# Three 16-DMA block spreads rewritten as four DRAM writes and one read; one normalisation moved between engines

## The chip, the cores and the metric

One core of one Trainium2 chip runs the whole kernel. The metric is the device time of one execution in microseconds, median of the runs. A profiled execution of the kernel before gives the rows below.

## What is computed

Four conditional layers are applied to x of shape (2, 1024, 256) in float32, each with a residual. `language_ids`, `type_label`, `subject_id` and `indices` are one number for each of the two sequences and choose the weights.

```python
# layer 0: adapter, then a layer norm over the 256 features
h = relu(x @ W1[id] + b1[id])
y = x + h @ W2[id] + b2[id]
x = x + (y - mean(y)) * rsqrt(var(y) + 1e-5) * gamma[id] + beta[id]
# layer 1: two gated feed-forwards, mixed by a gate that reads the first token of the sequence
e = (gelu(x @ Wi0[id]) * (x @ Wi1[id])) @ Wo[id]
s = (gelu(x @ sWi0) * (x @ sWi1)) @ sWo
w = softmax(relu(concat(e[:, 0], s[:, 0]) @ g0) @ g1)
x = x + e * w[0] + s * w[1]
# layer 2: one linear map; layer 3: feed-forward of 1024 with erf gelu
x = x + x @ W[id].T + b[id]
h = gelu(x @ W1 + b1)
x = x + concat(h @ W2 + b2, h @ We[id] + be[id])
```

## The kernel before

The 2048 tokens are cut into four chunks of 512 (`NC`, `T`); a sequence is two chunks. Activations lie with the features on the partitions: `xs[:, c, k]` is 128 features by 512 tokens, `k` one of two halves. Each weight and each activation is split into an upper half (FP32R) and the rest, and `product3` makes each product of three matmuls of 128x128 by 512 columns (lines 422 to 424).

**The main loop.** Chunk 0 goes through layer 1 in 16 steps `s` (eight of the expert, eight of the shared net). In a step TensorE does 12 matmuls up (`l1_up`) and, two steps behind, 6 down (`l1_dn`). ScalarE makes the GELU of the first half (line 749) and, later, the upper half of the product (753); VectorE makes the product itself (913) and its lower half (921). There are two PSUM pairs, so `l1_up(s)` waits until the product of step `s - 2` is done (line 537). Chunk 1 follows in 16 steps, and at its step 5 the gate of the first sequence is made: VectorE works out its input and four products with g0 between its own steps (lines 940 to 952), then TensorE sums them (`gate_hidden`, line 602).

**Layer 0** of chunk 0 runs ahead of all that. Layer 0 of chunks 1 to 3 is woven into the steps of chunk 0 by tables: for each engine a `WOVEN` table (for VectorE also `WOVEN_FIRST`) names the parts that follow in step `s`. VectorE's `WOVEN_FIRST` parts stand behind the product (913), its `WOVEN` parts behind the lower half (921); ScalarE's stand behind the upper half (753). The order on each engine is thus written out by hand, and each engine runs its list in order. `NF` is 8, so `NF + 5` is step 13.

The layer norm of chunks 1 to 3 works with tokens on the partitions, in `z[:, c]`, 128 tokens by four tiles of 256 features. After the sums and the statistics come, for each of these chunks:

- `l0_deviation` on ScalarE: a square root into `sd`;
- `l0_normalize` on VectorE (line 834): one reciprocal, then four instructions of 128x256 on `z` (line 839);
- `l0_flip_blocks` on VectorE (line 850): two transposes in blocks of 32x32 (line 858) from `z[:, c]` into `blocks`, which is the place of `z[:, 0]`. All chunks use this one buffer, so the flip of chunk 2 or 3 waits until the blocks of the chunk before have been read;
- `spread_blocks` on SyncE (line 225): the blocks must still be moved between the four groups of 32 partitions. Sixteen DMAs of 32 KB, each 32 partitions by 1 KB, go from `blocks` to `turned[c]`, which is the place of `z[:, c]`;
- `l0_finish` on VectorE (line 862): multiplies by gamma and adds to `xs` (line 869). For chunk 3 it stands behind the lower half of step 0 of chunk 1, and waits for the spread there.

SyncE's queue holds the weight loads as well: `spread_blocks(1)` stands between two pieces of the shared net, `spread_blocks(2)` after the layer-2 weights, and `spread_blocks(3)` after the third piece of layer 3. GpSimd makes the lower halves of weight pieces (line 344), then the halves of chunk 1's layer-0 result (lines 326 and 329) and of the layer-2 weights, and waits with layer 3's until `l0_finish(3)` is done.

**The start.** TensorE begins with matmuls on a zero tile (`keep_busy`, line 440, tile `warm`, set by VectorE) until the first operands have landed.

Of the kernel before, what the change touches and what calls it, by code (L numbers as in the profile page):

```python
# [27 lines left out]
F32 = mybir.dt.float32  # L28
F32R = mybir.dt.float32r
ALU = mybir.AluOpType  # L30
ACT = mybir.ActivationFunctionType
AX_X = mybir.AxisListType.X

P = 128
NB, SEQ, D = 2, 1024, 256
KB = D // P
T = 512
NC = NB * SEQ // T
# [3 lines left out]
NF = F // P  # L42
# [10 lines left out]
NT = T // P  # L53
ROW = 128
Q = 32
NQ = P // Q
# [13 lines left out]
Q_E0, Q_S, Q_L2A = 0, NF, 2 * NF  # L70
# [30 lines left out]
def build(nc, x, x_tok, ids, l0_c, l1_e, l1_s, g0, g1,  # L101
          l2_w, l2_b, l3_w, l3_we, l3_b1, l3_bo, out):
    with ExitStack() as ctx:
        def sb(name, shape, dt=F32):
            return ctx.enter_context(nc.sbuf_tensor(name, shape, dt))

        def sem(name):
            return ctx.enter_context(nc.semaphore(name))
# [21 lines left out]
        zero = sb("zero", [P, 1])  # L130
# [11 lines left out]
        with ExitStack() as early:  # L142
            def sb0(name, shape):
                return early.enter_context(nc.sbuf_tensor(name, shape, F32))
            l0c = sb0("l0c", [P, NB, L0_COLS])
            h0 = sb0("h0", [A + 1, CPB, T])
            h0_pair = sb0("h0_pair", [P, CPB, TPB * P])
            z = sb0("z", [P, NC, NT, D])
            ident = sb0("ident", [P, P])
            eps = sb0("eps", [P, 1])  # L150
            scrap = sb0("scrap", [P, 1])
            warm = sb0("warm", [P, P])
            stats = sb0("stats", [P, NC, NT, 6])
            mv = sb0("mv", [P, NC, NT, 2])
            sd = sb0("sd", [P, NC, NT])
            rs = sb0("rs", [P, NC, NT])
        l3h, l3l = (ctx.enter_context(nc.sbuf_tensor(f"l3{n}", [P, NF, C3], F32R, align_bytes=ROW)) for n in "hl")

        ps = ctx.enter_context(nc.psum_tensor("ps", [P, 8, T], F32))
# [7 lines left out]
        l0_a_ps = [[ps[:, n], ps[:, m]] for n, m in ((2, 3), (5, 4), (6, 7), (6, 7))]  # L167
        l0_t_ps = ps[:, 0:KB, :]

        blocks = z[:, 0].rearrange("p n d -> p (n d)").rearrange("p (q w) -> p q w", q=NQ)  # L170
        turned = [z[:, c].rearrange("p n d -> p (n d)").rearrange("p (a w) -> p a w", a=NQ) for c in range(NC)]

# [6 lines left out]
        raw_landed = [sem(f"raw_landed{u}") for u in range(SLOTS)]  # L179
        stored = sem("stored")  # L180
        zero_ready, ones_ready, ident_zero, ident_ready = sem("zero_ready"), sem("ones_ready"), sem("ident_zero"), sem("ident_ready")
        eps_ready, one_row, warm_ready = sem("eps_ready"), sem("one_row"), sem("warm_ready")
        l0_b2 = sem("l0_b2")
        l0_h, l0_relu, l0_xb, l0_a, l0_z = (sem("l0_" + n) for n in ("h", "relu", "xb", "a", "z"))
        l0_stats, l0_mv, l0_sd, l0_rs = (sem("l0_" + n) for n in ("stats", "mv", "sd", "rs"))
        l0_norm, l0_t, l0_x1 = (sem("l0_" + n) for n in ("norm", "t", "x1"))
        l0_flip = sem("l0_flip")
        turn_landed = [sem(f"turn_landed{c}") for c in range(NC)]
        first_a, first_x = sem("first_a"), sem("first_x")
        hi_act = sem("hi_act")  # L190
# [19 lines left out]
        def _(sp):  # L210
# [14 lines left out]
            def spread_blocks(c):  # L225

                sp.wait_ge(l0_flip, KB * c)
                for a in range(NQ):
                    for q in range(NQ):
                        sp.dma_start(turned[c][q * Q:(q + 1) * Q, a],  # L230
                                     blocks[a * Q:(a + 1) * Q, q]
                                     ).then_inc(turn_landed[c], 16)

            def load_we(q, b):
                sp.wait_ge(pieces_split, q - SLOTS + 1)
# [63 lines left out]
            for j in range(SLOTS, NF):  # L299
                load_piece(Q_S + j, rows(l1_s)(j))  # L300
                if j == SLOTS + 1:
                    spread_blocks(1)
            load_l2(Q_L2A, 0)
            spread_blocks(2)
            for j in range(SLOTS):
                load_piece(Q_L3 + j, rows(l3_w)(j))
                if j == SLOTS - 2:
                    spread_blocks(3)
# [14 lines left out]
        def _(pool):  # L323
# [53 lines left out]
                for k in range(KB):  # L377
                    split(xs[:, c, k], x1h[:, k], x1l[:, k], splits_before + k).then_inc(x1_split, 1)

            pool.memset(zero[:], 0.0).then_inc(zero_ready, 1)  # L380
            pool.memset(ones[:], 1.0).then_inc(ones_ready, 1)
            pool.memset(ident[:], 0.0).then_inc(ident_zero, 1)
            pool.wait_ge(ident_zero, 1)
# [9 lines left out]
            n = 0  # L393
# [25 lines left out]
        def _(pe):  # L419
# [6 lines left out]
            def l0_hidden(c):  # L426
                b = c // CPB
                pe.wait_ge(x_landed[c], 16)
                pe.wait_ge(l0_landed[b], 16)
                if c == 2:  # L430
                    pe.wait_ge(l0_norm, NT)
                if c == 3:
                    pe.wait_ge(l0_z, KB * 2)
                for k in range(KB):
                    for h in range(KB):
                        mm = pe.matmul(l0_h_ps[c][h * A:(h + 1) * A], l0c[:, b, L0_W1 + k * A:L0_W1 + (k + 1) * A],  # L436
                                       xs[:, c, k, h * TPB * P:(h + 1) * TPB * P], start=(k == 0), stop=(k == KB - 1))
                mm.then_inc(l0_h, 1)

            def keep_busy(n):  # L440

                for _ in range(n):
                    pe.matmul(ps[:, 1, 0:P], warm[:], warm[:], start=True, stop=True)  # L443

            def first_tokens(tiles):

# [48 lines left out]
                     5: [(l0_hidden, 3)], 6: [(l0_adapted_pair, 3)]}  # L495


            pe.wait_ge(warm_ready, 1)
            keep_busy(10)
            l0_hidden(0)  # L500
            pe.wait_ge(ident_ready, 1)
            first_tokens(range(NT))
            pe.wait_ge(w2_landed[0], 16)
            first_adapted()
            l0_hidden(1)
            keep_busy(2)
            first_turn(between=range(TPB))
            l0_hidden(2)
# [161 lines left out]
        def _(act):  # L670
# [34 lines left out]
            def first_deviation(h):  # L705
                at = slice(h * TPB, (h + 1) * TPB)
                act.wait_ge(l0_mv, TPB * (h + 1))
                act.activation(sd[:, 0, at], mv[:, 0, at, 1], ACT.Sqrt, bias=eps[:]).then_inc(l0_sd, 1)

            def upper_half(q):  # L710
                hi, j = (eh, q - Q_E0) if q < Q_S else (sh, q - Q_S)
                act.wait_ge(raw_landed[q % SLOTS], 16 * (q // SLOTS + 1))
                act.activation(hi[:, j], raw[:, q % SLOTS], ACT.Copy).then_inc(hi_act, 1)
# [15 lines left out]
            for k in range(KB):  # L729
# [7 lines left out]
            WOVEN = {0: [(upper_half, 3), (l0_add_beta, 1)], 1: [(upper_half, 4), (l0_relu_pair, 2)],  # L737
                     2: [(upper_half, 5), (l0_add_beta, 2)], 3: [(upper_half, 6)], 4: [(upper_half, 7)],
                     5: [(upper_half, Q_S), (l0_relu_pair, 3)], 6: [(l0_deviation, 1), (l0_deviation, 2), (upper_half, Q_S + 1)],
                     NF + 3: [(upper_half, Q_S + 6), (l0_deviation, 3)], NF + 4: [(upper_half, Q_S + 7)]}  # L740
            WOVEN.update({s: [(upper_half, Q_S + s - 5)] for s in range(NF - 1, NF + 3)})
            WOVEN[NF].append((l0_add_beta, 3))

# [66 lines left out]

        @block.vector
        def _(dve):
            dve.memset(eps[:], LN_EPS).then_inc(eps_ready, 1)
            dve.memset(warm[:], 0.0).then_inc(warm_ready, 1)
            dve.memset(h0[A:A + 1], 1.0).then_inc(one_row, 1)

            def l0_add(c, k):
# [16 lines left out]
            def l0_normalize(c):  # L834
                dve.wait_ge(l0_sd, c + 2)
                dve.reciprocal(rs[:, c], sd[:, c]).then_inc(l0_rs, 1)
                dve.wait_ge(l0_rs, c + 2)
                for n in range(NT):
                    dve.tensor_scalar(z[:, c, n], z[:, c, n], mv[:, c, n, 0:1], rs[:, c, n:n + 1],  # L839
                                      ALU.subtract, ALU.mult).then_inc(l0_norm, 1)  # L840

            def first_finish():

                dve.wait_ge(l0_xb, 1)
                for k in range(KB):
                    dve.wait_ge(l0_t, k + 1)
                    dve.scalar_tensor_tensor(xs[:, 0, k], l0_t_ps[:, k], l0c[:, 0, L0_GAMMA + k:L0_GAMMA + k + 1],
                                             xs[:, 0, k], ALU.mult, ALU.add).then_inc(l0_x1, 1)

            def l0_flip_blocks(c):  # L850

                dve.wait_ge(l0_norm, NT * (c + 1))
                if c == 1:
                    dve.wait_ge(l0_t, KB)
                else:
                    dve.wait_ge(turn_landed[c - 1], 16 * NQ * NQ)
                for k in range(KB):
                    dve.transpose(blocks.rearrange("p q (k n t) -> p k n q t", k=KB, n=NT)[:, k],  # L858
                                  z[:, c, :, k * P:(k + 1) * P].rearrange("p n (q t) -> p n q t", q=NQ)
                                  ).then_inc(l0_flip, 1)  # L860

            def l0_finish(c):

                dve.wait_ge(l0_xb, c + 1)
                dve.wait_ge(turn_landed[c], 16 * NQ * NQ)
                for k in range(KB):
                    for h in range(KB):
                        rows = xs[:, c, k, h * TPB * P:(h + 1) * TPB * P].rearrange("p (a w) -> p a w", a=NQ)
                        last = dve.scalar_tensor_tensor(  # L869
                            rows, turned[c].rearrange("p a (k h w) -> p k h a w", k=KB, h=KB)[:, k, h],  # L870
                            l0c[:, c // CPB, L0_GAMMA + k:L0_GAMMA + k + 1], rows, ALU.mult, ALU.add)
                    last.then_inc(l0_x1, 1)
# [16 lines left out]
            for k in range(KB):  # L889
# [5 lines left out]
            WOVEN_FIRST = {1: [(l0_tile_stats, 1, 0)], 2: [(l0_tile_stats, 1, 1)], 4: [(l0_add, 2, 0)],  # L895
                           5: [(l0_tile_stats, 2, 0)], 6: [(l0_tile_stats, 2, 1), (l0_moments, 2)],
                           NF - 1: [(l0_flip_blocks, 1)], NF: [(l0_add, 3, 1)], NF + 2: [(l0_flip_blocks, 2)],
                           NF + 3: [(l0_moments, 3)], NF + 5: [(l0_flip_blocks, 3)]}
            WOVEN = {0: [(l0_add, 1, 1)], 2: [(l0_moments, 1)], 4: [(l0_add, 2, 1)],
                     NF - 2: [(l0_normalize, 1)], NF - 1: [(l0_add, 3, 0)], NF: [(l0_tile_stats, 3, 0)],  # L900
                     NF + 1: [(l0_normalize, 2)], NF + 2: [(l0_tile_stats, 3, 1)], NF + 3: [(l0_finish, 1)],
                     NF + 4: [(l0_normalize, 3)], NF + 6: [(l0_finish, 2)]}

            def x3_lower(c):
                dve.wait_ge(x3_hi, c + 1)
# [243 lines left out]
```

## Time and profile before

| | us |
|---|---|
| median of the runs | 388.07 (387.12 to 388.44) |
| the profiled execution, whole | 388.07 |
| its span, first to last instruction | 386.3 |
| TensorE busy | 379.1 |
| VectorE busy | 205.4 |
| ScalarE busy | 170.5 |
| GpSimd busy | 107.3 |

The granted clock of TensorE is 1.00 over the whole span on the page. Times in the rows are counted from the first instruction. A busy time is not a share of the bound: what counts is where TensorE waits, and for whom. In a timeline row, "idle before" in brackets is the idle time of that engine just ahead of the row with what ended it; rows with a count above 1 are neighbours that have been put together. DMA-issuing instructions on SyncE do not count as busy.

### The profile page before, as it was taken

The numbers are of one execution on the slowest core, as the hardware profiler recorded it, in microseconds if no ns is written. First come the engines' busy times: TensorE is split into PE (matmuls) and PEld (weight loads), VectorE is DVE, ScalarE is ACT, GpSimd is POOL, SyncE is SP. The second block draws the span as 40 slices with busy tenths as digits, with TensorE's granted clock in tenths as the row PEclk, the third lists the DMA queues.
The fourth block names the chain that finished last, engine by engine and source line by source line (L and its number), as shares of the span: only waits on it lengthen the run. The fifth ranks groups of instructions, "written<-read, shape, count | busy, mean of one in ns | idle before, by whom it ended". The sixth has DMA issues, their size and how long they took to land.

```text
span 386.3 us, 4778 instructions
## 1 busy us (share of the span) xinstructions
PE 379.1 (98%) x1692; PEld 310.6 (80%) x1692; DVE 205.4 (53%) x322; ACT 170.5 (44%) x257; POOL 107.3 (28%) x78
## 2 busy tenths in 40 slices
PE   8999999989999999999999999999999999999996
PEld 7687788868788888888888888888888888888884
DVE  1674677885968574374433333685532332345522
ACT  3775665623254423644332333574333233454542
POOL 0476454461891999702000000500200000000000
PEclk9999999999999999999999999999999999999999
DMA  6866224221342232000000000000100000000101
GB/s 206 326 210 226 85 71 147 79 58 54 76 130 82 60 105 54 3 0 32 24 0 2 0 0 2 0 1 3 54 0 2 0 0 2 0 0 2 54 0 54
DMA packets 13047, 21.27 MB, mean 55 GB/s; under 512 B 4450, under 2 KB 7394, under 8 KB 13026
## 3 DMA queue, kind: packets, MB, share of 16 engines
q1 hardware_dynamic: 12880, 20.47, 16.8%
q10 hardware_dynamic: 146, 0.52, 0.4%
q8 instruction: 13, 0.21, 0.2%
q14 instruction: 8, 0.07, 0.1%
HBM read 17.31 MB, written 2.10 MB: 50 GB/s over the span
## 4 chain that ended last, share of the span: by engine, by line
PE 82%; SPq 7%; DVE 6%; issue 2%; DMA 1%; ACT 1%; DVEq 0%
PE ps L422 26%; PE ps L423 26%; PE ps L424 26%; SPq L230 7%; DVE z L839 1%; DMA z<-z 1%; PE ps L443 1%; DVE hid L913 1%; DVE z L858 1%; PE ps L436 1%; DVE gate_t L952 1%; DVE hl L921 0%; PE ps L465 0%; PE ps L459 0%; DVE xs L869 0%
## 5 line engine op out<-in xcount | busy, mean ns | idle before, releaser
L913 DVE TENSOR_TENSOR hid<-ps,hid 128x512 f32<-128x512 f32 x64 | 44.1, 689 | 81.7 <-PE ps L424 72.4
L753 ACT ACTIVATE hh<-hid 128x512 fp32r<-128x512 f32 x64 | 40.5, 632 | 106.1 <-DVE hid L913 106.1
L921 DVE TENSOR_TENSOR hl<-hid,hh 128x512 fp32r<-128x512 f32 x64 | 52.3, 817 | 33.9 <-ACT hh L753 33.4
L749 ACT ACTIVATE hid<-ps 128x512 f32<-128x512 f32 x64 | 38.0, 594 | 45.0 <-PE ps L424 44.9
L1015 DVE TENSOR_TENSOR hl<-hid,hh 128x512 fp32r<-128x512 f32 x32 | 24.4, 764 | 38.9 <-ACT hh L783 38.8
L422 PE MATMUL ps<-x1h,eh 128*128 128x512 f32 x96 | 37.5, 391 | 0.0
L776 ACT ACTIVATE hid<-ps,l3b 128x512 f32<-128x512 f32 x32 | 22.1, 690 | 34.9 <-PE ps L424 33.4
L423 PE MATMUL ps<-x1h,el 128*128 128x512 f32 x96 | 37.4, 389 | 0.0
L424 PE MATMUL ps<-x1l,eh 128*128 128x512 f32 x96 | 37.4, 389 | 0.0
L422 PE MATMUL ps<-x1h,sh 128*128 128x512 f32 x96 | 37.3, 389 | 0.0
L423 PE MATMUL ps<-x1h,sl 128*128 128x512 f32 x96 | 37.3, 389 | 0.0
L424 PE MATMUL ps<-x1l,sh 128*128 128x512 f32 x96 | 37.3, 389 | 0.0
L422 PE MATMUL ps<-hh,l3h 128*128 128x512 f32 x64 | 25.1, 392 | 0.0
L422 PE MATMUL ps<-x3h,l3h 128*128 128x512 f32 x64 | 25.0, 390 | 0.0
L424 PE MATMUL ps<-x3l,l3h 128*128 128x512 f32 x64 | 24.9, 389 | 0.0
L424 PE MATMUL ps<-hl,l3h 128*128 128x512 f32 x64 | 24.9, 389 | 0.0
L422 PE MATMUL ps<-hh,sh 128*128 128x512 f32 x64 | 24.9, 389 | 0.0
L423 PE MATMUL ps<-hh,el 128*128 128x512 f32 x64 | 24.9, 389 | 0.0
L422 PE MATMUL ps<-hh,eh 128*128 128x512 f32 x64 | 24.9, 389 | 0.0
L423 PE MATMUL ps<-hh,sl 128*128 128x512 f32 x64 | 24.9, 389 | 0.0
L423 PE MATMUL ps<-x3h,l3l 128*128 128x512 f32 x64 | 24.9, 389 | 0.0
L424 PE MATMUL ps<-hl,sh 128*128 128x512 f32 x64 | 24.9, 389 | 0.0
(137 smaller groups left out, 749.0 us busy)
## 6 DMA issues: line engine op xcount, KB each, us to landing
raw<-l_e SPq DMA_DIRECT2D x16, 384.0 KB, 3.1
raw<-l_s SPq DMA_DIRECT2D x8, 384.0 KB, 3.6
out<-xs SPq DMA_DIRECT2D x8, 256.0 KB, 2.1
raw<-l_w SPq DMA_DIRECT2D x8, 224.0 KB, 2.6
xs<-x SPq DMA_DIRECT2D x3, 512.0 KB, 4.6
z<-x_tok SPq DMA_DIRECT2D x3, 512.0 KB, 7.6
z<-z SPq DMA_DIRECT2D x48, 32.0 KB, 1.8
xs<-x ACTq DMA_DIRECT2D x1, 512.0 KB, 3.4
```

Source lines behind the costliest of these rows:

```text
L230: sp.dma_start(turned[c][q * Q:(q + 1) * Q, a], blocks[a * Q:(a + 1) * Q, q]).then_inc(turn_landed[c], 16)
L422: pe.matmul(to, wh, xh, start=start, stop=False)
L423: pe.matmul(to, wl, xh, start=False, stop=False)
L424: return pe.matmul(to, wh, xl, start=False, stop=stop)
L436: mm = pe.matmul(l0_h_ps[c][h * A:(h + 1) * A], l0c[:, b, L0_W1 + k * A:L0_W1 + (k + 1) * A], xs[:, c, k, h * TPB * P:(h + 1) * TPB * P], ...
L443: pe.matmul(ps[:, 1, 0:P], warm[:], warm[:], start=True, stop=True)
L749: act.activation(hid[:, s % 2], up[s % 2][:, 0], ACT.Gelu_apprx_tanh).then_inc(l1_gelu, 1)
L753: act.activation(hh[:, slot(i, s)], hid[:, s % 2], ACT.Copy).then_inc(l1_hi, 1)
L776: act.activation(hid[:, j % 2], up[j % 2][:, 0], ACT.Gelu, bias=l3b1[:, j:j + 1]).then_inc(l3_gelu, 1)
L913: dve.tensor_tensor(hid[:, s % 2], up[s % 2][:, 1], hid[:, s % 2], ALU.mult).then_inc(l1_mul, 1)
L921: dve.tensor_tensor(hl[:, slot(i, s)], hid[:, s % 2], hh[:, slot(i, s)].bitcast(F32), ALU.subtract).then_inc(l1_split, 1)
L1015: dve.tensor_tensor(hl[:, slot(i, S1 + j)], hid[:, j % 2], hh[:, slot(i, S1 + j)].bitcast(F32), ALU.subtract).then_inc(l3_split, 1)
```

## The change

1. `spread_blocks(c)` writes the blocks into a DRAM buffer `mid` with four DMAs, one for each group of columns `q` (128 partitions by 1 KB, 128 KB each), then SyncE waits for all four and reads `mid` back into `turned[c]` with one DMA of 512 KB (128 partitions by 4 KB). On the DRAM side of a write the four groups `a` come first, then the 32 rows. The waits for the spread count one DMA instead of sixteen.
2. For chunk 3, VectorE's `l0_scale` makes the reciprocal and one 128x4 operation, `shift` = -mean / deviation, in the place of `l0_normalize(3)` (after the lower half of step 12). ScalarE normalises with four activations in step 13. The flip of chunk 3 moves on VectorE from behind the product of step 13 to behind that of step 14.
3. The dummies read a zero column, broadcast to 128x128, in place of the tile `warm`; there are 11 instead of 10 at the start. The column is now set by VectorE first of all, no longer by GpSimd.

```diff
+        mid = nc.dram_tensor("mid", (NC, NQ, Q, NQ, NT * KB * Q), F32, kind="Internal").ap()
@@ SyncE: spread_blocks(c)
                 sp.wait_ge(l0_flip, KB * c)
-                for a in range(NQ):
-                    for q in range(NQ):
-                        sp.dma_start(turned[c][q * Q:(q + 1) * Q, a],
-                                     blocks[a * Q:(a + 1) * Q, q]
-                                     ).then_inc(turn_landed[c], 16)
+                for q in range(NQ):
+                    sp.dma_start(mid[c, q].rearrange("r a w -> a r w"), blocks[:, q]).then_inc(mid_landed[c], 16)
+                sp.wait_ge(mid_landed[c], 16 * NQ)
+                sp.dma_start(turned[c], mid[c].rearrange("q r a w -> (q r) a w")).then_inc(turn_landed[c], 16)
@@ TensorE: keep_busy
-                    pe.matmul(ps[:, 1, 0:P], warm[:], warm[:], start=True, stop=True)
+                    pe.matmul(ps[:, 1, 0:P], zero[:].to_broadcast([P, P]), zero[:].to_broadcast([P, P]), start=True,
+                              stop=True)
...
-            pe.wait_ge(warm_ready, 1)
-            keep_busy(10)
+            pe.wait_ge(zero_ready, 1)
+            keep_busy(11)
@@ ScalarE
+            def l0_normalize(c):
+
+                act.wait_ge(l0_shift, 1)
+                for n in range(NT):
+                    act.activation(z[:, c, n], z[:, c, n], ACT.Identity, bias=shift[:, n:n + 1],
+                                   scale=rs[:, c, n:n + 1]).then_inc(l0_norm, 1)
...
-                     NF + 3: [(upper_half, Q_S + 6), (l0_deviation, 3)], NF + 4: [(upper_half, Q_S + 7)]}
+                     NF + 3: [(upper_half, Q_S + 6), (l0_deviation, 3)], NF + 4: [(upper_half, Q_S + 7)],
+                     NF + 5: [(l0_normalize, 3)]}
@@ VectorE
+            dve.memset(zero[:], 0.0).then_inc(zero_ready, 1)
             dve.memset(eps[:], LN_EPS).then_inc(eps_ready, 1)
-            dve.memset(warm[:], 0.0).then_inc(warm_ready, 1)
...
+            def l0_scale(c):
+
+                dve.wait_ge(l0_sd, c + 2)
+                dve.reciprocal(rs[:, c], sd[:, c]).then_inc(l0_rs, 1)
+                dve.wait_ge(l0_rs, c + 2)
+                dve.scalar_tensor_tensor(shift[:], mv[:, c, :, 0], -1.0, rs[:, c], ALU.mult, ALU.mult).then_inc(l0_shift, 1)
...
-                    dve.wait_ge(turn_landed[c - 1], 16 * NQ * NQ)
+                    dve.wait_ge(turn_landed[c - 1], 16)
...
-                           NF + 3: [(l0_moments, 3)], NF + 5: [(l0_flip_blocks, 3)]}
+                           NF + 3: [(l0_moments, 3)], NF + 6: [(l0_flip_blocks, 3)]}
...
-                     NF + 4: [(l0_normalize, 3)], NF + 6: [(l0_finish, 2)]}
+                     NF + 4: [(l0_scale, 3)], NF + 6: [(l0_finish, 2)]}
```

## Rows read from the trace of the kernel before

**Rows 1.** The page's part 1: busy time, share of the span and instructions of each engine.

```profile
PE 379.1 (98%) x1692; PEld 310.6 (80%) x1692; DVE 205.4 (53%) x322; ACT 170.5 (44%) x257; POOL 107.3 (28%) x78
```

**Rows 2.** TensorE's waits: line, awaited line, us in total, times, longest us.

```profile
PE ps L422 <- DVE hid L913: 1.8, 1, 1.8
```

**Rows 3.** TensorE's timeline: start, us, line, operation, count, idle before it.

```profile
78.27 0.39 PE L424 MATMUL ps<-hl,sh 128*128 128x512 f32 x1
80.44 0.47 PE L422 MATMUL ps<-x3h,sh 128*128 128x512 f32 x1 [1.79 <-DVE hid L913]
...
105.47 0.67 PE L602 MATMUL ps<-gate_t,ones 128*128 128x256 f32 x2 [0.26 <-DVE gate_t L952]
```

**Rows 4.** VectorE's timeline; 74.17 stands twice, first alone, then with its three successors.

```profile
64.13 1.63 DVE L921 TENSOR_TENSOR hl<-hid,hh 128x512 fp32r<-128x512 f32 x1
...
74.17 2.07 DVE L839 TENSOR_SCALAR z<-z,mv,rs 128x256 f32<-128x256 f32 x1
...
74.17 5.53 DVE L839 TENSOR_SCALAR z<-z,mv,rs 128x256 f32<-128x256 f32 x4
...
79.62 0.68 DVE L913 TENSOR_TENSOR hid<-ps,hid 128x512 f32<-128x512 f32 x1
80.22 1.29 DVE L858 STREAM_TRANSPOSE z<-z 128x512 f32<-128x512 f32 x2
```

**Rows 5.** GpSimd's timeline beside that.

```profile
74.25 1.84 POOL L344 TENSOR_TENSOR sl<-raw,sh 128x768 f32 x1 [3.75 <-ACT sh L713]
...
79.63 1.28 POOL L329 TENSOR_TENSOR x1l<-xs,x1h 128x512 fp32r<-128x512 f32 x1
```

**Rows 6.** The chain of waits: start, us, what.

```profile
90.96 1.84 DMA z<-z
...
93.30 1.27 DVE xs L869 x3
```

**Rows 7.** ScalarE's timeline.

```profile
54.92 1.32 ACT L697 ACTIVATE xs<-xs,l0c 128x512 f32<-128x512 f32 x2
...
80.33 0.63 ACT L753 ACTIVATE hh<-hid 128x512 fp32r<-128x512 f32 x1 [5.79 <-DVE hid L913]
80.87 0.58 ACT L749 ACTIVATE hid<-ps 128x512 f32<-128x512 f32 x1
```

**Rows 8.** SyncE's queue of DMA issues: start, us, line, tiles, count.

```profile
51.45 10.12 SPq L230 DMA_DIRECT2D z<-z  x16
...
81.54 10.02 SPq L230 DMA_DIRECT2D z<-z  x16
```

**Rows 9.** DMA queues; DMA issues with KB each and median us to landing.

```profile
q10 hardware_dynamic: 146, 0.52, 0.4%
...
out<-xs SPq DMA_DIRECT2D x8, 256.0 KB, 2.1
...
xs<-x ACTq DMA_DIRECT2D x1, 512.0 KB, 3.4
...
ids_s<-ids ACTq DMA_DIRECT2D x1, 0.0 KB
```

**Rows 10.** Busy time by stretch; the last two columns are DMA share and GB/s.

```profile
84.00:88.00 4.00, 4.00 (x19) 3.34 (x18) 3.30 (x8) 1.33 (x3) 0.00 (x0) 1.00 0.22 56
182.65:183.30 0.65, 0.65 (x4) 0.54 (x3) 0.00 (x0) 0.32 (x1) 0.00 (x0) 1.00 0.98 369
```

**Rows 11.** Line 218, loads of 384 KB above all: us from issue to landing.

```profile
DMA to landing us min/median/max: 2.4/3.0/5.1
```

**Rows 12.** TensorE's timeline near the start.

```profile
3.39 2.34 PE L443 MATMUL ps<-warm 128*128 128x128 f32 x10
5.68 1.76 PE L436 MATMUL ps<-xs,l0c 128*64 128x256 f32 x8
...
10.13 1.08 PE L436 MATMUL ps<-xs,l0c 128*64 128x256 f32 x8
```

**Rows 13.** VectorE's timeline at the start.

```profile
0.87 0.17 DVE L814 MEMSET warm<- 128x128 f32 x1
```

More of the change, by code:

```diff
@@ L151, in build @@
             scrap = sb0("scrap", [P, 1])
-            warm = sb0("warm", [P, P])
+            shift = sb0("shift", [P, NT])
             stats = sb0("stats", [P, NC, NT, 6])
@@ L181, in build @@
         zero_ready, ones_ready, ident_zero, ident_ready = sem("zero_ready"), sem("ones_ready"), sem("ident_zero"), sem("ident_ready")
-        eps_ready, one_row, warm_ready = sem("eps_ready"), sem("one_row"), sem("warm_ready")
+        eps_ready, one_row = sem("eps_ready"), sem("one_row")
         l0_b2 = sem("l0_b2")
@@ L187, in build @@
         l0_flip = sem("l0_flip")
+        l0_shift = sem("l0_shift")
+        mid_landed = [sem(f"mid_landed{c}") for c in range(NC)]
         turn_landed = [sem(f"turn_landed{c}") for c in range(NC)]
@@ L378, in split_x1 @@
                     split(xs[:, c, k], x1h[:, k], x1l[:, k], splits_before + k).then_inc(x1_split, 1)
-            pool.memset(zero[:], 0.0).then_inc(zero_ready, 1)
             pool.memset(ones[:], 1.0).then_inc(ones_ready, 1)
@@ L864, in l0_finish @@
                 dve.wait_ge(l0_xb, c + 1)
-                dve.wait_ge(turn_landed[c], 16 * NQ * NQ)
+                dve.wait_ge(turn_landed[c], 16)
                 for k in range(KB):
```

## The prediction

> **What bounds the kernel now.** I read the page's first part, then TensorE's waits, then the chain of waits, and last the timelines of VectorE, ScalarE, GpSimd and SyncE where the chain passes. In the first part look at PE: busy for 379.1 of 386.3 us [rows 1]. TensorE is the bound, and an edit off it can give back only what TensorE idles. In the region that the change touches there are two such places: 1.8 us behind VectorE's line 913 [rows 2] and 0.26 us behind the gate's line 952, at 105.47 [rows 3]. The matmuls around the first show it: the last one before starts at 78.27, they are 0.23 apart, the next starts at 80.44 instead of 78.50, so 1.94 us are lost [rows 3].
>
> Why TensorE waits at 80.44: in chunk 0, layer-1 step 15 may not overwrite its PSUM pair before the product of step 13 (line 913). VectorE did that product at 79.62 because it was in `l0_normalize(3)` from 74.17 to 79.70 [rows 4]. Four instructions took 5.53 us; the first took 2.07. GpSimd began a subtraction at 74.25 that ended at 76.09 and was busy on to 80.91 [rows 5]. VectorE's SBUF-only work stood still beside it.
>
> The second wait has a longer history, and the chain of waits shows it: the third spread's last DMA lands at 92.80, `l0_finish(3)` runs to 94.57, then VectorE works almost without a gap on to the gate's product, behind which TensorE goes on at 105.47 [rows 3, 6]. So landing to TensorE is 12.67 us, and TensorE meets that chain with only 0.26 us to spare. This is the fact on which my forecast turns: **once the first wait is removed, TensorE comes to the gate about 1.9 us earlier, and the third spread must also be about that much earlier, or the wait only moves there.**
>
> **The change part by part.** (1) *ScalarE normalises chunk 3.* Removed from VectorE: 5.53 us. Added there: the reciprocal, as before (0.17), and one 128x4 operation with two SBUF operands. Will that small one escape GpSimd? The old first instruction began at 74.17, ahead of GpSimd's 74.25, and still ended at 76.24 [rows 4, 5]; I take the new one to end at 76.2 too (bounds 74.4 and 76.2). Then: product of step 13, 0.68, to 76.9, before TensorE needs it at 78.5, so the 1.94 us go. ScalarE's copy 0.63, to 77.6; its wait for `shift` is over by then. Four Identity activations of 128x256: two of 128x512 took 1.32 [rows 7], so one of ours lies between 0.33 and 0.66; I take 0.45, in all 1.8, to 79.4. No table load stands before the old Identity pair, so none is added. Queued behind these on ScalarE is the next GELU (0.58), to 80.0, then VectorE's product of step 14, 0.7, to 80.6. TensorE wants that at 78.5 plus 18 matmuls of 0.23, 82.6, so there are 2 us of cover; without it each further us on ScalarE would be one on TensorE.
>
> (2) *The flip of chunk 3* moves from behind product 13 to behind product 14. It takes 1.29 [rows 4], so it ends near 81.8 and SyncE starts the spread near 81.8, against 81.54 before [rows 8]: 0.26 later, although the normalisation left VectorE. (If the small operation slips ahead of GpSimd, all of it is 1.7 earlier.) `l0_finish(2)` and the split of step 14 now come behind that flip and while GpSimd is still working; what they lose is covered, since the product of step 15 is wanted only near 86.7.
>
> (3) *The spread through DRAM.* Removed: 16 DMAs, issued 0.63 apart (10.02 / 16), from 81.54 to the last landing at 92.80, a trip of 11.26 us [rows 6, 8]. Added: four writes of 128 KB, a wait of SyncE for all four, one read of 512 KB. No row shows a DMA like these writes. Their SBUF side has 128 rows, but their DRAM side is ordered with the four quarters outermost. How a DMA is shared among engines can be read from ScalarE's queue: it issued two DMAs, the 512 KB of x and the one row of ids [rows 9], and carried 146 packets: 128 rows and 1 row, and 17 more. Sixteen of these fit one completion from each engine for the 128-row DMA, and one fits a single engine for the one-row DMA. So the engine count follows the rows, and I take the four quarters to go to **four engines**. The Trainium skill ("DMA: Bandwidth & Descriptors", section "Why a DMA increments its semaphore by 16 and not by 1") says the same of the outermost dimension that is not 1: the largest number up to 16 that divides both sides' counts. The 17 packets agree with it; a count of four is shown by no row of this trace.
>
> The price. A lone store to DRAM moves 369 GB/s at a DMA share of 0.98, 23.5 per busy engine; the old spread moves 56 at 0.22, 15.9 per busy engine [rows 10]. Four engines thus need 5.6 to 8.2 us for 512 KB. I take 8.2, since the old spread has the same 1 KB rows out of the same tile. Before and after it: a store of 256 KB lands in 2.1 us [rows 9], of which 0.7 is its data at 369 GB/s, so 1.4 is fixed; 0.1 for SyncE's wait. The read: 512 KB in 128 rows took 3.4 beside other loads [rows 9]; 384 KB took 2.4 at the least [rows 11], which with 0.4 for another 128 KB is 2.8; I take 3.0. Trip: 1.4 + 8.2 + 0.1 + 3.0 = **12.7 us**, 1.44 longer than before; ends 10.0 (5.6 and 2.8, rounded) and 13.1.
>
> Behind SyncE's new wait stand two layer-1 pieces and the layer-2 weights after chunk 1, and weight pieces after 2 and 3. Before, SyncE was busy issuing for 10 us there [rows 8]; now it is busy or waiting for about 9.7, so they leave when they did: nothing.
>
> Chunk 1's trip ends at 51.45 + 12.7 = 64.15 instead of 62.8; the flip of chunk 2 waits that 1.35 us more, and the split behind it (64.13 to 65.76 before [rows 4]) moves to 67.1. TensorE reads it 42 matmuls of 0.227 before 78.50, at 68.97: hidden, 1.9 us to spare. Chunk 2 lands at 52.95 + 2 x 12.7 = 78.4 (0.1 and 1.3 for the flip and 0.1 for the issue are in the 52.95), before the flip of chunk 3 at 80.6: hidden too. The weights that follow chunk 1 may cost it half a us more on those engines; still hidden.
>
> (4) *Dummies.* They wait for a memset of 128x128 that takes 0.17 [rows 13]; with one column, and first in VectorE's order, they can start some 0.15 earlier. Two more passes at 0.21 (ten in 2.34 with the last one's 0.4 [rows 12]) end 0.27 later: TensorE's first real matmul is 0.1 later, if its operands have landed by then (bounds 0 and 0.3). Those real ones, 8 in 1.76 against 8 in 1.08 later [rows 12], run at little over half the later rate, though the page's clock row is even there, so a rise that comes earlier could give back up to 0.7; nothing here says that it will. The broadcast column: the gate's matmul reads its broadcast ones and shows nothing odd (2 passes of 256 columns in 0.67 [rows 3]), so 0.
>
> **Sum.** TensorE leaves the gate at 105.47 + 0.26 (later spread) + 1.44 (longer trip) = 107.17, that is 1.7 later. The 1.94 us that were freed at 80.44 turn into waiting there. With 0.1 from the dummies: +1.8. The profiled execution took 388.07 (span 386.3, the rest lies around it), which is also the median of the runs, so **389.9 us**. By the ends of the trip, and half a us for weights in the way, this case reaches from 387.1 to 390.8.
>
> **Rivals.** (a) *All sixteen engines share each write.* Then three issues at 0.63, a landing of 2.1, 0.1 and 3.0: a trip of 7.1, the third spread is 3.9 earlier, more than TensorE can use; it saves its two waits, 1.94 + 0.26, less 0.1: 386.0. For it: all large DMAs of the trace have 32 or 128 rows outermost and use all engines. Against it: the count of 17. This is the other side, and it decides once the trip is under 9 us. (b) *The small operation slips ahead of GpSimd.* All in (1) and (2) is 1.7 earlier: 388.2. For it: the operation has 4 columns; against it: row 74.17. (c) *Engines that read one block of rows hold each other up*, more than in the old spread, since each of the four streams 32 rows. For it: 15.9 against 23.5 GB/s. At worst a pair shares one engine's 23.5: 47 GB/s, 11.2 us, a trip of 15.7. From a trip of 13.8 on, chunk 2 lands after product 14 and the flip of chunk 3 waits for it, so each further us counts three times: in the middle, at 14.8, chunk 2 lands at 82.55, the third spread starts at 84.05, 2.5 later, and ends 3.5 later still: 394.2; from 391 to 397. The Trainium skill ("SBUF — State Buffer", section "Door 1: The DMA port swizzle") has partitions that lie 32 apart on one DMA port, and by it the first two quarters, and the last two, would meet in this way; no row here shows two such quarters read at once.
>
> **How the numbers follow.** Chances: the forecast 0.46, (a) 0.14, (b) 0.17, (c) 0.23. A change under 0.3% (1.2 us) cannot be told from none here. Slower by more: (c), two thirds of the forecast case, and a little of (b): 0.54. Within: 0.14 of the forecast and 0.12 of (b): 0.26. Faster: (a), 0.04 of (b), 0.02 of the forecast: 0.20. The range takes in (a) and (b) and the lower half of (c): 385.7 to 393.5.
>
> **What would show it.** The trip: from the first write's issue to the landing of the read, 12.7 against 7.1, and the DMA share near 0.25 during the writes. TensorE's wait behind line 913 near 80 gone, the one behind the gate's product grown to about 3.9 (1.7 + 1.94 + 0.26). VectorE's first new operation ending at 76.2 or at 74.4. ScalarE's four activations at 0.45. I am wrong if the writes use all engines, if the gate chain shortens when it starts later, or if TensorE loses time at a place that I took for covered.

## The result, and the profile after

The changed kernel takes **385.91 us** in the median (385.54 to 386.56), the kernel before 388.25 beside it (387.12 to 388.73): a ratio of **0.995, interval 0.9931 to 0.9968**. That is 2.3 us faster; a later set of runs gave 386.38 against 388.01, 1.6 us. The forecast was 389.9, slower. The profiled execution of the changed kernel took 386.56 with a span of 384.7, so 1.5 less than that of before, whose profile took 388.07 with a span of 386.3. All lines below are of the changed kernel until an experiment is named; its line numbers are shifted (930 is the product that was 913, 604 the gate's matmul that was 602).

The page's part 1 shows TensorE as busy as before, on a shorter span [rows 1]:

```profile
PE 378.9 (98%) x1694; PEld 310.9 (81%) x1694; DVE 202.0 (53%) x319; ACT 172.4 (45%) x261; POOL 108.3 (28%) x77
```

TensorE's waits (line, awaited line, us in total, times, longest):

```profile
PE ps L444 <- DVE zero L823: 0.9, 1, 0.9
PE ps L604 <- DVE gate_t L969: 0.9, 1, 0.9
PE ps L521 <- ACT x3h L740: 0.5, 1, 0.5
```

The 1.8 behind the product [rows 2] is gone, as forecast. The gate's wait is 0.9, where 3.9 were forecast. To see why, follow the third spread: VectorE's timeline first, then GpSimd's, ScalarE's and SyncE's (start, us, line, operation; in brackets the idle time before it and what ended it).

```profile
74.07 0.16 DVE L865 SCALAR_TENSOR_TENSOR shift<-mv,rs 128x4 f32<-128x4 f32 x1
74.47 0.69 DVE L930 TENSOR_TENSOR hid<-ps,hid 128x512 f32<-128x512 f32 x1 [0.24 <-ACT hid L759]
...
78.32 0.69 DVE L930 TENSOR_TENSOR hid<-ps,hid 128x512 f32<-128x512 f32 x1 [1.76 <-ACT hid L759]
78.92 1.29 DVE L875 STREAM_TRANSPOSE z<-z 128x512 f32<-128x512 f32 x2
...
91.41 1.67 DVE L886 SCALAR_TENSOR_TENSOR xs<-z,l0c,xs 128x256 f32<-128x256 f32 x4 [2.27 <-DMA z<-mid]
```

```profile
74.15 1.86 POOL L346 TENSOR_TENSOR sl<-raw,sh 128x768 f32 x1 [3.75 <-ACT sh L722]
```

```profile
75.73 2.07 ACT L716 ACTIVATE z<-z,shift,rs 128x256 f32<-128x256 f32 x4
77.70 0.58 ACT L759 ACTIVATE hid<-ps 128x512 f32<-128x512 f32 x1
```

```profile
80.25 2.20 SPq L232 DMA_DIRECT2D mid<-z  x4
88.08 0.33 SPq L234 DMA_DIRECT2D z<-mid  x1
```

Two things stand here. First, the small operation began at 74.07, 0.08 ahead of GpSimd's 74.15, and took **0.16**: it was not held. The old first instruction had the same lead and took 2.07 [rows 4, 5]. So the product of step 13 follows at 74.47 and the spread starts at 80.25, 1.29 earlier than before [rows 8]. Second, writes and read together: from 80.25 to the landing at 91.32, a trip of **11.06 us**, as the chain of waits has it (start, us, what):

```profile
81.92 6.14 DMA mid<-z
...
88.08 3.24 DMA z<-mid
...
91.81 1.27 DVE xs L886 x3
...
103.92 0.67 PE ps L604 x2
```

From the landing to TensorE leaving the gate it is 12.6 us (12.67 before). TensorE leaves at 103.92, 1.55 earlier than at 105.47 [rows 3]: 1.29 from the earlier start, 0.20 from the shorter trip (11.26 before), 0.06 from the rest. The span is 1.6 shorter: that is where the time came from.

Not all of it belongs to the change. Layer 1 began 0.10 earlier here than in the profile of before (15.06 and 15.16; see the last section). Counted from there, the spread starts 1.19 earlier and TensorE leaves the gate 1.45 earlier. A second profile of the changed kernel (experiment 9) has layer 1 from 14.56, and its queue and chain read:

```profile
79.77 2.20 SPq L232 DMA_DIRECT2D mid<-z  x4
...
87.56 3.65 DMA z<-mid
...
103.82 0.67 PE ps L604 x2
```

There the spread starts 1.17 earlier, counted from layer 1, but the trip is 11.44, 0.18 longer than the old one, and TensorE leaves the gate 1.05 earlier. The earlier start is in both profiles. The shorter trip is not: in experiments 2, 5, 6 and 7 the trips are 11.5 to 11.7.

The busy table by stretches, while the writes run and while the read runs (from:to, length, PE, PEld, DVE, ACT, POOL busy, granted clock, DMA share, GB/s):

```profile
82.00:88.00 6.00, 6.00 (x28) 4.97 (x27) 5.05 (x7) 1.34 (x3) 2.00 (x2) 1.00 0.25 84
88.50:91.50 3.00, 3.00 (x15) 2.49 (x14) 0.73 (x2) 0.40 (x1) 0.00 (x0) 1.00 0.71 251
```

A share of 0.25 is four of 16 engines, as forecast; but 84 GB/s are 21 for each, against the 15.9 that I took from the old spread [rows 10].

### The profile page after: what moved, and what is told of

Read it like the earlier page. It is cut to its first block, busy times and chain, and to the rows that moved or that the text cites. A ratio compares the mean times of both kernels' runs of the same rounds, so it can differ in the third digit from the quotient of the medians.

```text
span 384.7 us, 4749 instructions
## 1 busy us (share of the span) xinstructions
PE 378.9 (98%) x1694; PEld 310.9 (81%) x1694; DVE 202.0 (53%) x319; ACT 172.4 (45%) x261; POOL 108.3 (28%) x77
## 4 chain that ended last, share of the span: by engine, by line
PE 83%; DVE 6%; DMA 5%; ACT 3%; issue 2%; SPq 1%; DVEq 0%; ACTq 0%
PE ps L423 26%; PE ps L425 26%; PE ps L424 26%; DMA mid<-z 3%; DMA z<-mid 2%; PE ps L444 1%; DVE hid L930 1%; DVE z L875 1%; PE ps L437 1%; SPq L232 1%; DVE gate_t L969 1%; DVE z L849 1%; DVE hl L938 1%; ACT z L716 0%; PE ps L467 0%
## 5 line engine op out<-in xcount | busy, mean ns | idle before, releaser
L328 POOL TENSOR_TENSOR x1h<-xs,zero 128x512 fp32r<-128x512 f32 x6 | 7.6, 1269 | 62.9 <-PE ps L425 62.9
```

The source lines that it names most:

```text
L328: pool.tensor_tensor(hi, src, zero[:].to_broadcast(src.shape) if src.ndim == 2 else zero[:].unsqueeze(1).to_broadcast(src.shape), ALU.add) ...
```

## The experiments

**1. The normalisation alone.** The kernel before with ScalarE's normalisation of chunk 3 and the moved flip; the 16 DMAs and the old dummies stay.

```diff
...
+                dve.reciprocal(rs[:, c], sd[:, c]).then_inc(l0_rs, 1)
+                dve.wait_ge(l0_rs, c + 2)
+                dve.scalar_tensor_tensor(shift[:], mv[:, c, :, 0], -1.0, rs[:, c], ALU.mult, ALU.mult).then_inc(l0_shift, 1)
...
+                for n in range(NT):
+                    act.activation(z[:, c, n], z[:, c, n], ACT.Identity, bias=shift[:, n:n + 1],
+                                   scale=rs[:, c, n:n + 1]).then_inc(l0_norm, 1)
...
-                           NF + 3: [(l0_moments, 3)], NF + 5: [(l0_flip_blocks, 3)]}
+                           NF + 3: [(l0_moments, 3)], NF + 6: [(l0_flip_blocks, 3)]}
```

> The kernel before with the normalisation of chunk 3 on ScalarE and the flip moved, nothing else of the change. Theory G (the landing of the third spread sets when TensorE leaves the gate, 12.6 us later): VectorE's 128x4 operation is not held up, the third spread starts near 80.3 instead of 81.54, its trip stays 11.3, TensorE leaves the gate near 104.2 instead of 105.47; the time falls by 1.2 to 1.5 us. Rival D (the way through DRAM is what pays, since it frees SyncE and shortens all three spreads): at most 0.5 us of gain.

Measured: 386.26 against 387.95, ratio 0.9959 (0.9946 to 0.9972), 1.7 us faster. VectorE's timeline, SyncE's queue, and TensorE's waits:

```profile
74.16 0.17 DVE L865 SCALAR_TENSOR_TENSOR shift<-mv,rs 128x4 f32<-128x4 f32 x1
```

```profile
80.33 10.03 SPq L232 DMA_DIRECT2D z<-z  x16
```

```profile
PE ps L604 <- DVE gate_t L969: 1.1, 1, 1.1
```

The small operation is free again, the spread starts at 80.33, and the wait that is left is the gate's. This part alone brings the gain of the whole change, within the intervals.

**2. The DRAM way alone.** The kernel before with four writes and one read in `spread_blocks`, all else as it was.

```diff
...
-                for a in range(NQ):
-                    for q in range(NQ):
-                        sp.dma_start(turned[c][q * Q:(q + 1) * Q, a],
-                                     blocks[a * Q:(a + 1) * Q, q]
-                                     ).then_inc(turn_landed[c], 16)
+                for q in range(NQ):
+                    sp.dma_start(mid[c, q].rearrange("r a w -> a r w"), blocks[:, q]).then_inc(mid_landed[c], 16)
+                sp.wait_ge(mid_landed[c], 16 * NQ)
+                sp.dma_start(turned[c], mid[c].rearrange("q r a w -> (q r) a w")).then_inc(turn_landed[c], 16)
...
```

> The kernel before with the spreads through DRAM, nothing else of the change. Theory G: the trip is 11.1 instead of 11.3, the third spread starts where it did, TensorE still waits 1.8 us behind line 913 and leaves the gate 0.1 to 0.3 earlier; no change that can be measured. Rival D: a gain of 1 us or more.

Measured: 388.24 against 387.95, ratio 1.0012 (0.9999 to 1.0025). TensorE's waits and the chain:

```profile
PE ps L423 <- DVE hid L914: 1.8, 1, 1.8
...
PE ps L603 <- DVE gate_t L953: 0.5, 1, 0.5
```

```profile
82.34 6.15 DMA mid<-z
88.51 3.68 DMA z<-mid
```

The product's wait stays, the gate's is 0.5 against 0.26 [rows 3]. Issued at 80.67 and landed at 92.19, the trip is 11.5, 0.26 longer than the old one. The DRAM way gives nothing here, and costs no more than 0.3%.

**3. The dummies alone.** The kernel before with the zero column, set by VectorE first, and 11 pairs.

```diff
...
-                    pe.matmul(ps[:, 1, 0:P], warm[:], warm[:], start=True, stop=True)
+                    pe.matmul(ps[:, 1, 0:P], zero[:].to_broadcast([P, P]), zero[:].to_broadcast([P, P]), start=True,
+                              stop=True)
...
-            keep_busy(10)
+            keep_busy(11)
...
```

> The kernel before with the new dummies alone. Theory: TensorE starts near 0.93 instead of 1.09, the first real matmul comes 0.2 later and runs a little more of its time at the full rate; the time stays within 0.3 us. Rival: the missing 0.8 us between the profiled executions (1.5 apart) and the medians (2.3 apart) is theirs: a gain of 0.5 to 1 us.

Measured: 387.44 against 387.95, ratio 1.0002 (0.9986 to 1.0018): no difference. (The two medians are 0.5 apart, where single executions of either kernel lie between 387.1 and 389.0; the ratio with its interval is what counts.)

**4. The buffer turned round.** The changed kernel with `mid` ordered so that each write has 128 rows outermost on both sides. The turn is then made by the reads, of 32 rows each.

```diff
-        mid = nc.dram_tensor("mid", (NC, NQ, Q, NQ, NT * KB * Q), F32, kind="Internal").ap()
+        mid = nc.dram_tensor("mid", (NC, NQ, NQ, Q, NT * KB * Q), F32, kind="Internal").ap()
...
-                    sp.dma_start(mid[c, q].rearrange("r a w -> a r w"), blocks[:, q]).then_inc(mid_landed[c], 16)
+                    sp.dma_start(mid[c, q].rearrange("a r w -> (a r) w"), blocks[:, q]).then_inc(mid_landed[c], 16)
...
-                sp.dma_start(turned[c], mid[c].rearrange("q r a w -> (q r) a w")).then_inc(turn_landed[c], 16)
+                for q in range(NQ):
+                    sp.dma_start(turned[c][q * Q:(q + 1) * Q], mid[c, q].rearrange("a r w -> r a w")).then_inc(turn_landed[c], 16)
...
```

> The changed kernel, with the DRAM buffer ordered so that each write has 128 rows on both sides, and the read cut into four of 32 rows. Theory G with engines by rows: the writes use 16 engines and land 3.8 us after the first issue instead of 7.8, the trip is about 7.9 instead of 11.06, the wait for the gate's product (0.9) goes, and nothing else limits: 0.9 us less than the changed kernel, near 385.0. Rival (the engine count is not the limit): the trip stays near 11 and so does the time.

Measured: **384.83** against 387.95, ratio 0.9927 (0.9908 to 0.9946): faster than both kernels. SyncE's queue, TensorE's waits, and the stretch in which the third writes run:

```profile
78.63 1.78 SPq L232 DMA_DIRECT2D mid<-z  x4
81.80 1.74 SPq L235 DMA_DIRECT2D z<-mid  x4
```

```profile
PE ps L445 <- DVE zero L824: 0.9, 1, 0.9
PE ps L522 <- ACT x3h L741: 0.6, 1, 0.6
```

```profile
80.00:82.00 2.00, 2.00 (x10) 1.65 (x10) 2.00 (x2) 0.00 (x0) 1.92 (x2) 1.00 0.57 190
```

The writes are all landed 3.17 us after the first issue (78.63 to 81.80) instead of 7.83, the DMA share is 0.57 instead of 0.25, and no wait at the gate is left. The outermost dimension on the DRAM side alone had kept the writes on four engines.

**5. The hold put back.** The changed kernel with one instruction of the old form, of which nothing is used, ahead of `shift`.

```diff
+                dve.tensor_scalar(gate_t[:], z[:, c, 0], mv[:, c, 0, 0:1], rs[:, c, 0:1], ALU.subtract, ALU.mult)
                 dve.scalar_tensor_tensor(shift[:], mv[:, c, :, 0], -1.0, rs[:, c], ALU.mult, ALU.mult).then_inc(l0_shift, 1)
```

> The changed kernel with one more VectorE instruction ahead of the small one that makes shift: the old form, 128x256 with two column operands; its result is not used. Theory S (a 128x256 operation is held up by GpSimd's subtraction, one of 4 columns is through before it): the new one takes 2.0 us, shift is ready near 76.3 or later, the third spread starts 1.7 to 2 us later and TensorE leaves the gate that much later: 1.7 to 2.0 us above the changed kernel, near 387.8. Rival (no hold at this place any more): 0.41 us for the new one and 0.4 us of time.

Measured: 389.07 against 388.08, ratio 1.0023 (1.001 to 1.0036): slower than before, and some 2.7 us above the changed kernel (386.38 in its later set). VectorE's timeline, TensorE's waits, and the two places in TensorE's timeline:

```profile
73.35 2.07 DVE L865 TENSOR_SCALAR gate_t<-z,mv,rs 128x256 f32<-128x256 f32 x1
75.34 0.99 DVE L866 SCALAR_TENSOR_TENSOR shift<-mv,rs 128x4 f32<-128x4 f32 x1
76.26 0.68 DVE L931 TENSOR_TENSOR hid<-ps,hid 128x512 f32<-128x512 f32 x1
```

```profile
PE ps L423 <- DVE hid L931: 1.8, 1, 1.8
PE ps L604 <- DVE gate_t L970: 1.7, 1, 1.7
```

```profile
96.07 0.47 PE L423 MATMUL ps<-x1h,eh 128*128 128x512 f32 x1 [1.80 <-DVE hid L931]
...
106.15 0.67 PE L604 MATMUL ps<-gate_t,ones 128*128 128x256 f32 x2 [1.68 <-DVE gate_t L970]
```

The held instruction and, behind it, `shift` take 3.0 us here, and the spread starts at 82.01. The waits stand where a late landing is felt: the first is not the old one near 80 but one at 96.07, for a product behind `l0_finish(3)` in VectorE's list; the second is at the gate. Together they are 3.5 us. That is the forecast's mechanism: what is freed near 80 is waited for behind the third spread. The hold is longer than the one I forecast, by the 0.99 of `shift`; the next two have one of the forecast's length.

**6 and 7. What escapes the hold.** The changed kernel with, ahead of `shift`, in experiment 6 a wide instruction of the new form (128x256), in experiment 7 a small one of the old form (128x4); nothing of either is used. The first line is 6, the second 7.

```diff
+                dve.scalar_tensor_tensor(gate_t[:], z[:, c, 0], -1.0, z[:, c, 1], ALU.mult, ALU.mult)
...
+                dve.tensor_scalar(gate_t[:, 0:4], z[:, c, 0, 0:4], mv[:, c, 0, 0:1], rs[:, c, 0:1], ALU.subtract, ALU.mult)
```

> The changed kernel with one more instruction of the small one's own form, scalar_tensor_tensor, over 128x256 ahead of it; its result is not used. If width decides (theory S), it is held to 76.1 as well, about 2 us. If the form decides, it takes near 0.4 us.

> The changed kernel with one more instruction of the old form, tensor_scalar, over 4 columns ahead of the small one; its result is not used. Theory S: 0.1 to 0.2 us, but it puts the small one 0.15 later, beyond the start of GpSimd's subtraction, so that one may now be held, 1.9 us. If the form decides, the new one itself is held.

Measured: both 388.05 against 388.08, ratios 1.0001 (0.9985 to 1.0016) and 1.0001 (0.9986 to 1.0015): one hold of about 2 us, and the whole gain is gone. VectorE's and GpSimd's timelines of experiment 6, then VectorE's and GpSimd's of 7:

```profile
73.87 0.42 DVE L865 SCALAR_TENSOR_TENSOR gate_t<-z 128x256 f32<-128x256 f32 x1
74.21 1.81 DVE L866 SCALAR_TENSOR_TENSOR shift<-mv,rs 128x4 f32<-128x4 f32 x1
```

```profile
73.95 2.04 POOL L346 TENSOR_TENSOR sl<-raw,sh 128x768 f32 x1 [3.76 <-ACT sh L722]
```

```profile
73.48 1.94 DVE L865 TENSOR_SCALAR gate_t<-z,mv,rs 128x4 f32<-128x4 f32 x1
75.33 0.15 DVE L866 SCALAR_TENSOR_TENSOR shift<-mv,rs 128x4 f32<-128x4 f32 x1
```

```profile
73.56 1.83 POOL L346 TENSOR_TENSOR sl<-raw,sh 128x768 f32 x1 [3.75 <-ACT sh L722]
```

The size doesn't decide. All these first instructions begin 0.08 us ahead of GpSimd. The old form, one tensor with two columns as operands, is held at 128x4 (1.94) as at 128x256 (2.07); the new form, two tensors, gets through at 128x256 (0.42) as at 128x4 (0.16). But the new form is held too if it begins after GpSimd: 1.81 at 74.21.

Nor is the old form held everywhere on so short a lead. In the normalisation of chunk 2, which stays on VectorE, the last of its four instructions begins 0.06 ahead of GpSimd and takes 0.41, and it is GpSimd's row that grows. These are the two rows in the changed kernel:

```profile
60.08 0.41 DVE L849 TENSOR_SCALAR z<-z,mv,rs 128x256 f32<-128x256 f32 x1
```

```profile
60.14 2.05 POOL L346 TENSOR_TENSOR sl<-raw,sh 128x768 f32 x1 [3.17 <-ACT sh L722]
```

That instruction follows three of its own form; the held ones come first behind the reciprocal and a wait for it. So the form decides at this place, and not as a rule.

The Trainium skill ("SBUF — State Buffer", section "SBUF: two separate sides") says that the port pair which VectorE and GpSimd share goes, for a whole instruction, to whichever of the two starts first, where VectorE's has two SBUF inputs and GpSimd's reads SBUF, or where VectorE's runs in a two-port mode. The two-tensor rows agree: in experiment 6 it was GpSimd's row that grew, to 2.04 from 1.86, and so does the row of chunk 2. The rows of the old form behind the reciprocal don't: by their recorded starts they were first by the same 0.08 and lost. Why they lose there on so short a lead, no run here shows.

**8. Two engines.** The changed kernel with eight writes, each of two quarters, so that the outermost count on the DRAM side is 2.

```diff
-                    sp.dma_start(mid[c, q].rearrange("r a w -> a r w"), blocks[:, q]).then_inc(mid_landed[c], 16)
-                sp.wait_ge(mid_landed[c], 16 * NQ)
+                    for half in range(2):
+                        a = slice(half * NQ // 2, (half + 1) * NQ // 2)
+                        sp.dma_start(mid[c, q, :, a].rearrange("r a w -> a r w"), blocks[half * P // 2:(half + 1) * P // 2, q]).then_inc(mid_landed[c], 16)
+                sp.wait_ge(mid_landed[c], 16 * 2 * NQ)
```

> The changed kernel with eight writes of two outermost quarters each instead of four of four. Engines by the outermost count: two engines, DMA share 0.125 during the writes, 512 KB in 12.5 us at the 21 GB/s per engine of the changed kernel, a trip near 17.5. Each spread then waits for the one before (landings near 69, 88 and 107), TensorE leaves the gate near 119 to 120 instead of 103.9: 401 to 403. Rival (the count of engines does not follow the outermost count): share and trip as in the changed kernel, 386.

Measured: 400.67 against 388.08, ratio 1.0322 (1.029 to 1.0353), a little under the 401 to 403 expected. The busy table while the first writes run and around TensorE's wait, and TensorE's waits:

```profile
53.00:63.00 10.00, 10.00 (x46) 8.29 (x45) 5.46 (x12) 7.25 (x11) 4.24 (x4) 1.00 0.13 45
...
105.50:111.00 5.50, 3.69 (x9) 2.95 (x10) 4.77 (x11) 2.35 (x4) 3.75 (x4) 0.50 0.08 14
112.00:114.00 2.00, 2.00 (x10) 1.68 (x9) 1.96 (x4) 0.07 (x1) 1.83 (x3) 1.00 0.44 107
```

```profile
PE ps L425 <- DVE hid L932: 10.0, 3, 8.1
```

A share of 0.13 is two engines, at 22.5 GB/s each. A trip takes 17.3 us (50.79 to 68.05), the flips of chunks 2 and 3 wait 6.96 and 3.02 us for the trip before them, and the third read lands at 104.8: each late trip delays the next, as rival (c) had it. TensorE waits 8.1 us at once, from 99.2 to 107.3. In the second line, which begins while it still waits, the granted clock stands at 0.50 (1.2 GHz); in the third it is back at 1.00.

**9. The changed kernel and experiment 4 side by side**, in one set of runs.

> The changed kernel again, beside the kernel before and beside the one with 128-row writes on one chip. If the parts add up (normalisation 1.6, way through DRAM between -0.6 and 0.1, dummies about 0): 1.4 to 1.9 us below the kernel before.

> The changed kernel with writes of 128 rows again. Theory G: the wait of 0.9 for the gate's product is all that the faster writes can give: 0.7 to 1.1 us below the changed kernel of the same call. Rival (the shorter trips of the first two spreads count too): more than 1.5 us.

Measured: 386.38 (ratio 0.996, 0.9946 to 0.9974) and 384.80 (0.9918, 0.99 to 0.9936) against 388.01. The turned buffer is worth 1.6 us more than the change as it was made. That is not the 0.7 to 1.1 expected but the size that the rival asked for, in which the shorter trips of the first two spreads count too. The wait that it can win back is 0.9 in one profile of the changed kernel and 1.3 in the other, so 0.3 to 0.7 of it isn't accounted for. Part of this may be the start of the executions: counted from layer 1, the two profiles with the turned buffer (368.6 and 368.5) are 1.0 to 1.6 shorter than the two of the changed kernel (369.6 and 370.1). That leaves 0.2 to 0.4 in which no wait of TensorE is seen; whether it is the rival's, stays open.

## Why the prediction was wrong

**Right:** TensorE as the bound and its two waits; the first wait removed; four engines for the writes (share 0.25). The Trainium skill's rule on the outermost dimension ("DMA: Bandwidth & Descriptors", section "Why a DMA increments its semaphore by 16 and not by 1") agrees with 4 and, in experiment 8, with 2. Right too: the fixed chain from landing to gate (12.6 for 12.67), and the covers: the flip of chunk 2 waited 1.26 us for its read, and TensorE had no wait from it. The dummies cost nothing that can be measured.

Two steps failed. The first moved the sum by 1.55 us; the second by 1.64 in the first profile and by 1.0 to 1.3 in the others.

**Wrong: step (1), "I take the new one to end at 76.2 too".** It ended at 74.23, ahead even of the lower bound of 74.4. With that, step (2)'s flip was not 0.26 later but the spread started 1.29 earlier, together 1.55 us. The reasoning was that an operation with two SBUF operands that starts where the old one started is held as the old one was. Experiments 6 and 7 show that at this place, with the same lead, the form decides and not the size. Rival (b) named this branch, with "1.7 earlier" and a chance of 0.17, but for another reason (4 columns), which experiment 7 takes away. Where the hold is put back, in experiments 5 to 7, the gain is gone.

**Wrong in size: step (3), the trip of 12.7.** The engine count was right, the rate was not: 21 GB/s for each engine instead of 15.9. Writes and SyncE's wait took 7.83 instead of 9.7, the read 3.24 instead of 3.0 (3.7 in other profiles), together 11.06, so 1.64 less. In the second profile it is 1.26 less, in experiments 2, 5, 6 and 7 1.0 to 1.2. I took the lower rate because the rows are as long as in the old spread; but that was issued 0.63 us apart, 32 rows at a time, and its row [rows 10] doesn't tell what an engine does with a whole block of rows queued. The nearer row was the lone store's 23.5. Rival (c)'s reason, engines that hold each other up, falls: each moves 21 where four run and 22.5 where two run. The Trainium skill's port rule ("SBUF — State Buffer", section "Door 1: The DMA port swizzle"), by which quarters 32 partitions apart meet at one port, is not seen as a cost at these rates.

For the first profile the two close the account: +1.8 - 1.55 - 1.64 is -1.4, and the profiled executions differ by -1.5. That they agree so closely is in part luck, as that profile has the shortest third read. With its trip but the hold in place the sum would have been 388.07 + 0.26 - 0.20 + 0.1 = 388.2, and with the trip of 11.44, 388.6; experiments 6 and 7 took 388.05, no change. So the hold, which the forecast counted on and which did not come, is the difference between no gain and the gain; the trip's size turned next to no change into slower.

**Small terms:** four activations took 2.07 instead of 1.8, covered. Most of the gate's wait of 0.9 follows from the forecast's own sum with the right start and trip: 1.94 freed + 0.26 - 1.55 is 0.65, and with the 0.1 by which layer 1 began earlier 0.75; the last 0.14 is open.

## What to carry to other kernels

When a chain of work, and not the busy engine, sets the end, ask of each instruction on it when it starts and in what form: a neighbour with shared access can be harmless to one form and cost 2 us with another, and a row of the old form doesn't price the new one. A recorded lead of 0.06 to 0.08 us didn't tell here which of the two would be held. Price a DMA with few engines from the rate of a fully loaded engine, not from a spread that is issue-bound. And order a bounce buffer so that its writes have many rows outermost on both sides: here that, with the read cut into four, took the writes from 7.8 to 3.2 us and the kernel 1.6 us further down.

## What the runs showed that was not expected

The first matmuls ran at the lower rate for a different time in different executions. In TensorE's timeline of the changed kernel the first eight real ones took 1.42 us, in that of experiment 3 1.08, with a wait for their data:

```profile
5.92 1.42 PE L437 MATMUL ps<-xs,l0c 128*64 128x256 f32 x8
...
15.06 0.47 PE L521 MATMUL ps<-x3h,eh 128*128 128x512 f32 x1 [0.55 <-ACT x3h L740]
```

```profile
5.45 1.08 PE L434 MATMUL ps<-xs,l0c 128*64 128x256 f32 x8 [0.18 <-DMA l0c<-l_c]
...
14.26 0.47 PE L518 MATMUL ps<-x3h,eh 128*128 128x512 f32 x1 [0.55 <-ACT x3h L730]
```

Layer 1 begins at 15.16 in the profile of before, at 15.06 here, at 14.28 in that of experiment 2 (old dummies) and at 14.26 in that of experiment 3: up to 0.9 us that belongs to the execution and to neither kind of dummies. It can be one reason why two profiles and two medians need not differ by the same amount (1.5 and 2.3 us here), and why effects under a microsecond were read from the waits and not from the spans alone.
